# Dense experts of two layers: token weights applied to the expert outputs, experts of layer 1 in pairs

### What does this kernel compute?

```python
# layer 0: 8 experts, F = 512
h = silu(xf @ W1e + b1e)
y = h @ W2e + b2e
acc = acc + we[:, None] * y                  # over the experts e
# layer 1: 8 experts, F = 448
h1 = einsum('th,efh->tef', x, w1)
h3 = einsum('th,efh->tef', x, w3)
inter = silu(h1) * h3 * g[:, :, None]        # g: token weights
y = einsum('tef,ehf->th', inter, w2)
# layer 2: 15 experts and a shared one of twice the width, F = 128
a = gelu(gate) * xh * geglu_mult[:, None, :]
yexp = einsum('etf,edf->etd', a, fc2_w) + fc2_b[:, None, :]
y = einsum('etd,te->td', yexp, comb)         # comb: token weights
```

### What was edited?

Layers 0 and 1 go to a new helper, `dense_experts`. It leaves the hidden activations unweighed: VectorE multiplies the output of a chunk and an expert, out of PSUM, by the token weights (adding b2 in the same instruction in layer 0) and adds it to a sum in SBUF. Layer 1's weights are laid out anew, as four pairs of experts of 896 hidden rows, in seven blocks of 128; the middle block has 64 rows of either expert, so its down projection is two sets of three passes, into the banks of the two. The second half of the gate transposes comes behind the first two units of the up projection. Layer 2 stays in `experts`; its multiplier is no longer multiplied into the weights by GpSimd but goes into VectorE's weighing instruction.

```diff
     def split_w2(self, pool, e, s):
-        if self.mult is not None:
-            pool.tensor_tensor(self.w2_m[:, s, :], self.w2_s[:, s, :],
-                               self.mu_s[:, s, :].broadcast_to([self.FR, self.w2_m.shape[2]]), ALU.mult)\
-                .then_inc(self.w2_scaled.sem, 1)
-            pool.wait_ge(*self.w2_scaled(e + 1))
-        self.split(pool, self.w2_hi[:, s, :], self.w2_lo[:, s, :], self.w2_m[:, s, :], self.w2_high, self.w2_split, e)
+        self.split(pool, self.w2_hi[:, s, :], self.w2_lo[:, s, :], self.w2_s[:, s, :], self.w2_high, self.w2_split, e)
+def dense_experts(core, layer, E, FB, func, weights, kind, gate_w, gate_b=None, b1=None, G=1):
...
+    parts = weights.w1.shape[2] // (FB * P)
+    glu = parts == 2
+    U = B * FB
+    LAG = 4
+    R = 4 // parts
+    GR = G * E
+    MIXED = FB // 2 if G == 2 else FB
+    SUMS = G * B
+    DELAY = LAG + 2
+    BIAS = FB * parts
...
+        y_w = tmp("y_weighed", [P, 2, S])
+        y_sum = tmp("y_sum", [P, B, S])
+        bank_of = lambda b, g: b if G == 1 else 2 * (b % 2) + g
...
+                    for g in range(G):
+                        sp.dma_start(g_s[:, s, g, halves(k)],
+                                     core.g_rows[bass.ds(G * e + g, 1), halves(k)].broadcast_to([P, T // 2]))\
+                          .then_inc(gslot[s][k].sem, 16)
...
+                pool.wait_ge(*ln.tr(B))
+                pool.memset(y_sum[:], 0.0).then_inc(sum_cleared.sem, 1)
...
+                def up_proj(e, s, u, first):
+                    n = e * U + u
+                    c, f = divmod(u, FB)
+                    if u == 0:
+                        pe.wait_ge(*w1_split(e + 1))
+                    if first and f == 0:
+                        pe.wait_ge(*h_split(c + 1))
+                    if not (first and u < R):
+                        pe.wait_ge(*(product_made if glu else activated)(n - R + 1))
+                    for k in range(parts):
+                        w = slice((f * parts + k) * P, (f * parts + k + 1) * P)
+                        mm = three_passes(pe, up[:, u % R, k, :], w1_hi[:, s, w], w1_lo[:, s, w], h_hi[:, own(c)],
+                                          h_lo[:, own(c)])
+                    mm.then_inc(up_full.sem, 1)
+                def wait_bank(e, c, g):
+                    if G == 1:
+                        before, i = e - 1, c
+                    elif c < 2:
+                        before, i = e - 1, 2 * (c + 2) + g
+                    else:
+                        before, i = e, 2 * (c - 2) + g
+                    if old(before, 0):
+                        pe.wait_ge(*y_weighed(before * SUMS + i + 1))
+                def down_proj(e, s, u):
+                    n = e * U + u
+                    c, f = divmod(u, FB)
+                    if u == 0:
+                        pe.wait_ge(*w2_split(e + 1))
+                    pe.wait_ge(*a_made(n + 1))
+                    w = slice(f * P, (f + 1) * P)
+                    part = lambda r: (w2_hi[r, s, w], w2_lo[r, s, w], a_hi[r, u % 4, :], a_lo[r, u % 4, :])
+                    if f == 0:
+                        wait_bank(e, c, 0)
+                    if f == MIXED:
+                        wait_bank(e, c, 1)
+                        three_passes(pe, y_ps[:, bank_of(c, 0), :], *part(slice(0, P // 2)), start=False)
+                        mm = three_passes(pe, y_ps[:, bank_of(c, 1), :], *part(slice(P // 2, P)))
+                    else:
+                        mm = three_passes(pe, y_ps[:, bank_of(c, int(f > MIXED)), :], *part(slice(0, P)), start=f == 0)
+                    mm.then_inc(down_done.sem, 1)
+                def window(e, s, first=False, last=False):
+                    for u in range(U):
+                        up_proj(e, s, u, first)
+                        if first and u == 1:
+                            turn_gates(2)
+                            turn_gates(3)
+                        if u >= LAG:
+                            down_proj(e, s, u - LAG)
+                        elif not first:
+                            down_proj(e - 1, 1 - s, u - LAG + U)
+                    if last:
+                        for u in range(U - LAG, U):
+                            down_proj(e, s, u)
+                def turn_gates(b):
+                    pe.wait_ge(*router.ready(b // 2 + 1))
+                    for q in range(Q):
+                        mm = pe.transpose(y_ps[0:GR, b, q * P:(q + 1) * P], core.g[:, 0:GR, b * Q + q], core.ident[:])
+                    mm.then_inc(g_turned.sem, 1)
...
+                turn_gates(0)
+                turn_gates(1)
+                run(pe, window)
+                for b in range(B):
+                    pe.wait_ge(*y_scaled(b + 1))
+                    for q in range(Q):
+                        mm = pe.transpose(token_bank(b)[:, q * P:(q + 1) * P], y_sum[:, b, q * P:(q + 1) * P],
+                                          core.ident[:])
+                    mm.then_inc(y_turned.sem, 1)
+            @block.scalar
...
+                def high(n, u):
+                    act.wait_ge(*(product_made if glu else activated)(n + 1))
+                    if old(n, 4):
+                        act.wait_ge(*down_done(n - 4 + 1))
+                    act.copy(a_hi[:, u % 4, :], prod[:, u % 4, :]).then_inc(a_high.sem, 1)
+                def window(e, s, first=False, last=False):
+                    for u in range(U):
+                        n = e * U + u
+                        f = u % FB
+                        act.wait_ge(*up_full(n + 1))
+                        if u == 0 and b1 is not None:
+                            act.wait_ge(*bslot[s](16 * (e // 2 + 1)))
+                        if not (first and u < 4):
+                            act.wait_ge(*(product_made if glu else a_made)(n - 4 + 1))
+                        bias = b_s[:, s, parts * f:parts * f + 1] if b1 is not None else 0.0
+                        act.activation(act_s[:, u % 4, :], up[:, u % R, 0, :], func, bias=bias)\
+                           .then_inc(activated.sem, 1)
+                        if not (first and u < 1):
+                            high(n - 1, (u - 1) % U)
+                    if last:
+                        high(e * U + U - 1, U - 1)
...
+                    act.wait_ge(*y_summed((E - 1) * SUMS + (b + 1) * G))
+                    act.activation(y_sum[:, b, :], y_sum[:, b, :], ACT.Copy, scale=core.gate_f[:, 1, layer, b:b + 1])\
+                       .then_inc(y_scaled.sem, 1)
...
+            @block.vector
+            def _(dve):
+                def product(e, s, u, first):
+                    n = e * U + u
+                    dve.wait_ge(*activated(n + 1))
+                    if not (first and u < 4):
+                        dve.wait_ge(*a_made(n - 4 + 1))
+                    dve.tensor_tensor(prod[:, u % 4, :], up[:, u % R, 1, :], act_s[:, u % 4, :], ALU.mult)\
+                       .then_inc(product_made.sem, 1)
+                def low(n, u):
+                    dve.wait_ge(*a_high(n + 1))
+                    dve.tensor_tensor(a_lo[:, u % 4, :], prod[:, u % 4, :], a_hi[:, u % 4, :].bitcast(F32), ALU.subtract)\
+                       .then_inc(a_made.sem, 1)
+                last_unit = lambda i: i // G * FB + (MIXED if G == 2 and i % G == 0 else FB - 1)
+                def weigh(e, s, i, first):
+                    b, g = divmod(i, G)
+                    n = e * SUMS + i
+                    dve.wait_ge(*down_done(e * U + last_unit(i) + 1))
+                    if i % (SUMS // 2) == 0:
+                        dve.wait_ge(*gslot[s][i // (SUMS // 2)](16 * G * (e // 2 + 1)))
+                    if not (first and i < 2):
+                        dve.wait_ge(*y_summed(n - 2 + 1))
+                    out, y, rows = y_w[:, i % 2, :], y_ps[:, bank_of(b, g), :], g_s[:, s, g, own(b)]
+                    if b1 is not None:
+                        ins = dve.scalar_tensor_tensor(out, y, b_s[:, s, BIAS:BIAS + 1], rows, ALU.add, ALU.mult)
+                    else:
+                        ins = dve.tensor_tensor(out, y, rows, ALU.mult)
+                    ins.then_inc(y_weighed.sem, 1)
+                def add(e, i, first):
+                    b = i // G
+                    n = e * SUMS + i
+                    dve.wait_ge(*y_weighed(n + 1))
+                    if first and i == 0:
+                        dve.wait_ge(*sum_cleared(1))
+                    else:
+                        dve.wait_ge(*y_summed(n))
+                    dve.tensor_tensor(y_sum[:, b, :], y_sum[:, b, :], y_w[:, i % 2, :], ALU.add)\
+                       .then_inc(y_summed.sem, 1)
+                def sums_due(e, s, u, first, last):
+                    for i in range(SUMS):
+                        if last_unit(i) + DELAY == u:
+                            weigh(e, s, i, first)
+                        elif last_unit(i) + DELAY + 1 == u:
+                            add(e, i, first)
```

(238 more changed lines are left out.)

1 line of the change is left out of this document (removed).

### Where does the old version spend its time?

How to read it: one execution, slowest core, us unless ns; L and a number is a source line. 1 busy time by engine, 2 the same in 40 slices (tenths; PEclk the granted TensorE clock), 3 DMA queues, 4 the chain that set the end, 5 groups by cost and what they waited for, 6 DMA issues and landing times. The chain is left out here.

```text
span 2248.4 us, 32652 instructions
## 1 busy us (share of the span) xinstructions
PE 1896.2 (84%) x10132; PEld 1237.0 (55%) x10132; DVE 1665.5 (74%) x3143; ACT 1229.5 (55%) x2184; POOL 965.7 (43%) x1603
## 2 busy tenths in 40 slices
PE   5999999995999799984999995499789999997460
PEld 4555555553777544433777773378565565554360
DVE  4777777775899856656899984779967777775742
ACT  3666666663788645543555553355566666663330
POOL 4466666663122323333121200124447777774436
PEclk8999999997999879985999996599989999998685
DMA  4032323222321000001211000044303333333352
GB/s 154 9 29 29 29 28 29 28 25 33 104 68 35 11 1 1 1 1 35 88 47 53 28 1 4 18 144 145 103 3 36 30 35 32 34 33 29 136 149 65
DMA packets 109372, 104.88 MB, mean 47 GB/s; under 512 B 23177, under 2 KB 90724, under 8 KB 108582
## 3 DMA queue, kind: packets, MB, share of 16 engines
q1 hardware_dynamic: 105894, 94.69, 21.5%
q0 software_dynamic: 3328, 8.33, 1.2%
HBM read 74.44 MB, written 11.80 MB: 38 GB/s over the span
## 5 line engine op out<-in xcount | busy, mean ns | idle before, releaser
L695 ACT ACTIVATE probs_t<-p_ps 128x512 f32<-128x512 f32 (+3 forms) x512 | 258.4, 517 | 214.7 <-PE p_ps L571 198.4
L761 DVE TENSOR_REDUCE neg_max<-s_ps 128x1 fp32r<-128x512 f32 (+3 forms) x512 | 296.6, 579 | 70.0 <-PE s_ps L554 43.5
L1736 DVE TENSOR_TENSOR a_low_e<-weighed_e,a_high_e 128x512 fp32r<-128x512 f32 (+1 forms) x324 | 254.5, 786 | 0.3
L585 PE MATMUL o_ps<-probs_t,v 128*64 128x512 f32 (+3 forms) x1024 | 234.4, 537 | 2.3 <-POOL probs_t L447 2.2
L1655 ACT CAST a_high_e<-weighed_e 128x512 fp32r<-128x512 f32 (+1 forms) x324 | 199.2, 615 | 32.4 <-DVE weighed_e L1731 31.7
L567 PE MATMUL p_ps<-q_parts,k_parts_a 128*128 128x512 f32 (+3 forms) x512 | 216.5, 423 | 0.0
L91 PE MATMUL up_ps<-h_high_e,w_high_e 128*128 128x512 f32 (+1 forms) x520 | 208.9, 402 | 2.5 <-DVE product_e L1719 2.5
L1436 POOL TENSOR_TENSOR w_high_e<-w_slot_e,zeros 128x256 fp32r<-128x256 f32 (+3 forms) x49 | 61.8, 1261 | 342.7 <-PE up_ps L93 256.6
L93 PE MATMUL up_ps<-h_high_e,w_low_e 128*128 128x512 f32 (+1 forms) x520 | 206.0, 396 | 0.0
L92 PE MATMUL up_ps<-h_low_e,w_high_e 128*128 128x512 f32 (+1 forms) x520 | 205.7, 396 | 0.0
L551 PE MATMUL s_ps<-k_parts_a,q_parts 128*128 128x512 f32 (+3 forms) x512 | 184.4, 360 | 11.7 <-DVE z_inverse L775 11.5
(11 more groups left out here) (375 smaller groups left out, 4491.0 us busy)
## 6 DMA issues: line engine op xcount, KB each, us to landing
g_slot_e<-g_rows SPq DMA_DIRECT2D x66, 512.0 KB, 3.8
h_feat<-z_inverse SPq DMA_DIRECT2D x512, 32.0 KB, 2.8
slots_in<-zeros SPq DMA_DIRECT2D x16, 256.0 KB, 4.5
wq_slot<-l_wq SPq DMA_DIRECT2D x64, 64.0 KB, 2.4
wk_slot<-l_wk SPq DMA_DIRECT2D x64, 64.0 KB, 2.0
w_slot_e<-l_w SPq DMA_DIRECT2D x16, 256.0 KB, 2.9
sl_w<-l_w SPq DMA_DIRECT2D x4, 1024.0 KB, 9.9
se_xb<-slots_in SPq DMA_DIRECT2D x16, 256.0 KB, 5.0
```

The costliest lines, as they stand in the source:

```text
L585: mm = pe.matmul(o_ps[half(h), g % 2, seen(c)], core.v[:, batch(g) * Q + c, f:f + DV], pt[:, j % 4, c, seen(c)], start=c == 0, stop=c == Q ...
L695: act.activation(pt[:, j % 4, i, seen(i)], p_ps[:, i % 2, seen(i)], ACT.Exp).then_inc(probs.sem, 1)
L761: dve.tensor_reduce(nm[:, j % 2, i:i + 1], s_ps[:, i % 2, 0:keys(i)], AX_X, ALU.max, negate=True)\
L1736: dve.tensor_tensor(a_lo[:, u % 4, :], a_f[:, u % 4, :], a_hi[:, u % 4, :].bitcast(F32), ALU.subtract)\
```

### What were the times without the change?

| what | value |
|---|---|
| time, median of 3 runs | 2250.51 us (2246.29 to 2258.43) |
| the profiled execution: its own time / span | 2250.09 / 2248.4 us |
| TensorE matmul busy, whole span | 1896.2 us (84%) |
| VectorE busy | 1665.5 us (74%) |
| ScalarE busy | 1229.5 us (55%) |
| GpSimd busy | 965.7 us (43%) |
| mean granted TensorE clock | 0.908 |

### What did the forecast say?

TensorE was taken to bound all three expert stages at full clock, with VectorE close behind. The terms, -22.4 - 3 - 3.6 - 2 - 3 + 3 + 3 = -28 us, gave 2222 us, between 2211 and 2236.

### What happened to the run time?

New time over old: 0.9896, so faster.

The changed kernel takes 2230.9 us (median, 2227.98 to 2232.44) against 2250.27 us before. The two medians differ by 19.4 us, a quotient of 0.9914; the recorded ratio of the runs is 0.9896 with a 95% interval from 0.9878 to 0.9915, which holds both. The profiled execution's span fell from 2248.4 to 2227.0 us.

The account below looks back on a forecast made before the run.

Parts of the forecast that it names:

- VectorE's relief: Layer 1: VectorE drops from 384 instructions to about 194 us of work, so half of 6.5 us idle goes: 3 us.
- Passes of layer 1: Layer 1's units: pairs need 1056 passes instead of 1152; the 96 saved at 0.233 us give 22.4 us.
- Idle time given back: Layer 1: with VectorE at about 194 us against TensorE's 246, half of the 6.5 us idle goes, 3 us.
- The router: Start of layers 0 and 1: up projections ahead of the gates' second half save 1.5 us each, 3 in all.
- Layer 0: Layer 0: b2 matmuls go, 3.6 us; VectorE falls from 256 to 192 instructions, for 2 of 4 us idle.
- The tail: Behind the last matmul of layers 0 and 1: a weighing and an addition, 0.67 us each, add 3 us in all.
- Layer 2: Layer 2: three-operand weighing costs some 0.05 us more each; 68 of them on a nearly full VectorE add 3 us.
- The strongest way to the other side: Layers 0 and 1: half of 128 new weighings and additions hold TensorE 0.67 us each; 43 us back, 2265 us; slower 0.03.

Follow-up runs that it names:

- the unpaired kernel: Against the changed kernel, layer 1 in the new helper as eight single experts padded from 448 to 512 rows, not pairs; 2237.02 us, 0.9922 to before.

### Why was the prediction right, and too large?

The prediction was 2222 us, faster by 28, in a range from 2211 to 2236; the kernel took 2230.9, 19 us less than before. The direction and the range held, but the sum left out what GpSimd's weight splits cost, and sized VectorE's relief too small.

The main cause of the 19 us lies in layers 0 and 1. Weighing the outputs instead of the activations, and computing the experts in pairs, took 10.7 and 25.1 us off layer 1's units, and the new helper took 6.9 us off layer 0's stage. GpSimd's weight splits, whose instructions the pairs made about twice as long, took 22.1 us of it back: 13.2 in layer 1's units and 8.9 ahead of them.

That the time came out inside the range is in part luck. The sum lacked 23.6 us in layer 1 (those 22.1, and 1.5 that it counted as saved ahead of the units); against that, layer 1's units gave 35.8 us where the sum had 25.4, layer 0 gave 1.3 more, and layer 2 did not lose its 3.

- **Passes of layer 1.** Forecast: 96 fewer at 0.233 us, 22.4 us. With the GpSimd splits cut into short instructions, the units of the pairs take 240.4 us against 265.5 for unpaired experts: 25.1. The term held. The price came from dividing a window's busy time by all 1152 passes, though the window holds 1139 and some that ran slow behind waits; without gaps, in the unpaired kernel, it is 265.5 / 1140 = 0.233 us all the same. That the saving is larger fits the two half-height sets of a mixed block, which run side by side (last section).
- **VectorE's relief.** Forecast: 3 us of layer 1's idle time, half of it. Weighing the outputs without pairs took 10.7 us off layer 1's units (276.2 to 265.5 us). The idle time alone was too small a measure: 1139 passes kept TensorE busy 268.53 us before and 265.00 without pairs, in windows of the units, so some 3.5 us lay in slower passes. The likely reason for the whole is that VectorE was nearly full before, and that each time GpSimd held it for 2.6 us TensorE waited about a microsecond; no run separates this from the unpaired kernel's other differences (blocks of 128 rows, the up projections of the first units ahead of the second half of the gates).
- **Idle time given back, the step that failed.** I compared VectorE's total, 194 us, with TensorE's 246 and concluded that half of the 6.5 us of idle time would go; it grew to 10.1. A total says nothing of one long hold. GpSimd instructions of 3.2 to 4.3 us on 1792 columns held a VectorE addition for 4.47 us, and TensorE's two slots cover less than that: waits of 3.69 and 1.34 us, twice. With the same work in instructions of 448 columns the units fell from 253.6 to 240.4 us and the kernel to 2214.3 us.
- **The router, which the sum left out.** The sum had only a saving of 1.5 us there, for up projections ahead of the second half of the gates. Instead the third unit began 8.9 us later after the stage's start (49.1 against 40.2), because the splits of two pairs, 10.9 us each, hold the router's VectorE instructions. With the second pair's split put behind the router alone, the first gates came at 24.3 us instead of 34.1 and the kernel took 2220.8 us. The early projections bought little: ScalarE copies the second half of the gates and loads a table before its first activation, and from those gates to that activation it is 3.8 us after and 4.5 before. TensorE also idles 3.30 us behind the two early units, and its next passes run at a granted clock of 0.50, 0.43 us each, until 1078.5 us; before the change the clock stood at 1.00 when the third unit began.
- **Layer 0.** Forecast, all told: 3.6 for b2, 2 of idle, 1.5 for the start, less 1.5 for the tail, 5.6 us. The stage lost 6.9; with the old helper put back for layer 0 it was 216.3 us again, against 216.7 before. How much of it is b2's, no run shows.
- **The tail.** Forecast 1.5 us for each layer, measured 1.1 (in layer 1, from the last pass to the next stage, 3.4 to 4.5).
- **Layer 2.** Forecast 3 us more; its stage is 187.0 us in both. The weighing did grow, from 0.68 to 0.74 us an instruction where nothing held it. Why this cost nothing is open: TensorE was busy 144.31 of 149 us there and VectorE 139.69, which leaves VectorE a little room, and GpSimd's multiplication went at the same time.
- **The strongest way to the other side** had the new weighings and additions hold TensorE by their place in the queue, for 43 us. They are all in the kernel whose splits are cut short, and its TensorE is busy 239.20 of 240 us: it is the hold of an addition by GpSimd, not its own 0.68 us, that cost time.

For layer 1's stage the terms are -10.7 (relief) - 25.1 (pairs) + 13.2 (long splits in the units) + 8.9 (later third unit) + 1.1 (tail) = -12.6 us, as measured; they are differences between the same stretches in several kernels, so that they add up is no test of the causes. No kernel had both the short splits and the second pair's split behind the router.

### What carries over to other kernels?

When a change enlarges a tile, look at every engine that works on it whole: an off-path engine's longer instruction can hold another engine that is on the path, and what counts is the longest single hold against the slots that TensorE can work ahead, not the sum of busy times. Cut such work into pieces shorter than that slack inside a steady loop, and move it behind a chain of short dependent instructions altogether, where each piece would still be met. An idle share of a few per cent beside a nearly full engine can be worth recovering entirely.

### What did the runs show of the hardware?

A VectorE instruction that reads two SBUF tiles waited for the end of the GpSimd split beside it, at both of the sizes seen: an addition of 128x512 took 4.47 us beside a split of 4.32, and 0.68 elsewhere; an instruction of 128x64 took 3.86 us beside a split of 3.95, and 0.22 without it. Casts of one SBUF tile were held as well. One of 128x8 took 3.95 us beside a split of 4.31. One of 128x64 took 3.35 us in the changed kernel's router, through the end of a split and of the 1.80 us memset behind it that clears the new sum; without either it took 0.20.

Two sets of matmuls on 64 rows each run side by side. The six passes of a mixed block, with a pass before and two behind, in the kernel whose splits are cut to 448 columns:

```profile
1104.19 0.39 PE L93 MATMUL up_ps<-h_high_e,w_low_e 128*128 128x512 f32 x1
1104.50 0.51 PE L91 MATMUL y_ps<-a_high_e,w_high_e 64*128 64x512 f32 x2
1104.84 0.40 PE L92 MATMUL y_ps<-a_low_e,w_high_e 64*128 64x512 f32 x2
1105.07 0.40 PE L93 MATMUL y_ps<-a_high_e,w_low_e 64*128 64x512 f32 x2
1105.41 0.50 PE L91 MATMUL up_ps<-h_high_e,w_high_e 128*128 128x512 f32 x1
1105.74 0.39 PE L92 MATMUL up_ps<-h_low_e,w_high_e 128*128 128x512 f32 x1
```

From the start of the first of the six to the pass behind them it is 0.91 us, where six passes of 0.233 would take 1.40, though the program issues all three of one half before the other's. The change costs something on either side: the first of the six starts 0.31 us after the pass before it, and the second pass behind them 0.33 us after the first, instead of 0.23. From 1104.19 to 1105.74 eight passes take 1.55 us instead of 1.86; so a block saves some 0.31 us, and the sixteen of them an estimated 5 us. The Trainium skill, "TensorE: Matmul & The Clock Gate", section "Part 3: Packing small matmuls — row/col tiling", states that matmuls in separate tiles of the array run concurrently; the trace agrees, at about 1.3 times the rate here (1.40 against 1.08 us, with both delays counted).
